# GNN and four transformer layers on one core: the aggregation of six graph heads as three fp32r products instead of one fp32 product

### What does this kernel compute?

```python
h = (x @ W).reshape(n, H, C)                       # features, 256 x 768 a head
e = leaky_relu(alpha_s[src] + alpha_d[dst], 0.2)   # alpha_s, alpha_d from h
e = exp(e - segment_max(e, dst)[dst])
alpha = e / (segment_sum(e, dst)[dst] + 1e-16)
out = segment_sum(h[src] * alpha, dst) + b         # aggregation, then elu
...
h2 = elu(out) @ W2                                 # second layer, summed over the heads
x = x + gat(h2) + b2
```

### Which lines change?

For heads 1 to 6 the features and the turned weights are split into high and low fp32r parts and `aggregate` does three fp32r matmuls (`split3`) for each fp32 one. Heads 0 and 7, and the second layer, keep fp32.

- ScalarE: `h_high` is new, one copy of 128 x 1536 a head into `even_hi` or `odd_hi`; the eviction of the turned weights now writes the high part `gpT_hi`.
- VectorE: `h_low` is new, one subtraction of 128 x 1536 a head, and `graph_pT_low`, one of 128 x 512, which reads the bank and `gpT_hi`.
- Memory: `h_lo` lies on `h_nat` (the subtraction is in place), `odd_hi` on `x1`, `gpT_last` on `b2_sb`, and buffers of the start on `prod` and what follows it. `gpT_hi` and `gpT_lo` have one buffer where `gpT` had two.
- The add of `b2` to `res` moves from the end of the graph heads to head 2 on VectorE. ScalarE's hardware loop over heads becomes unrolled code.

The changes to semaphore declarations, to callers of `graph_pT`, and to the second layer's use of `gpT_last` are left out of the diff here; the helper `split3` was there before and is unchanged: `a_hi*b_hi`, `a_hi*b_lo`, `a_lo*b_hi` into one bank.

```diff
@@ -105,6 +105,8 @@
         hid_hi = sb("hid_hi", [P, KC + 1, N], F32R)
         hid_lo = sb("hid_lo", [P, KC + 1, N], F32R)
         res = sb("res", [P, NB, D])
+        with ExitStack() as hctx:
+            odd_hi = hctx.enter_context(nc.sbuf_tensor("odd_hi", [P, NB, D], F32R))
         x1 = sb("x1", [P, NB, D])
         ident = sb("ident", [P, P])
         rs_in = sb("rs_in", [P, NB])
...
@@ -123,14 +125,21 @@
             def gsb(name, shape, dt=F32):
                 return gctx.enter_context(nc.sbuf_tensor(name, shape, dt))
 
+            with ExitStack() as hctx:
+                h_lo = hctx.enter_context(nc.sbuf_tensor("h_lo", [P, 2, NB, D], F32R))
             h_nat = gsb("h_nat", [P, 2, NB, D])
+            h_hi = (gsb("even_hi", [P, NB, D], F32R), odd_hi)
             av = gsb("av", [P, 2, D])
             b2_sb = gsb("b2_sb", [P, D])
             count = gsb("count", [P, NB, N])
             mask = gsb("mask", [P, NB, N])
             z_sb = gsb("z_sb", [P, NB, N])
             e_sb = gsb("e_sb", [P, NB, N])
-            gpT = gsb("gpT", [P, 2, NB, N])
+            with ExitStack() as hctx:
+                gpT_first = hctx.enter_context(nc.sbuf_tensor("gpT_first", [P, NB, N], F32))
+            gpT_hi = gsb("gpT_hi", [P, NB, N], F32R)
+            gpT_lo = gsb("gpT_lo", [P, NB, N], F32R)
+            gpT_last = b2_sb[:, 0:NB * N].rearrange("p (b n) -> p b n", b=NB)
             elu = gsb("elu", [P, 3, 2, 2, N])
             elu_y, elu_m, elu_g = elu[:, 0], elu[:, 1], elu[:, 2]
 
...
@@ -139,6 +148,15 @@
                                 elu[:, 1].rearrange("p b c n -> p (b c n)"),
                                 elu[:, 2].rearrange("p b c n -> p (b c n)"),
                                 x1[:, :, :].rearrange("p b n -> p (b n)"))]
+            with ExitStack() as hctx:
+                def early(name, shape, dt=F32):
+                    return hctx.enter_context(nc.sbuf_tensor(name, shape, dt))
+
+                buckets = early("buckets", [NBUCKET, REL])
+                rel_sb = early("rel_sb", [NBUCKET, H])
+                dist = early("dist", [H, REL])
+                idx_i = early("idx_i", [P, 2, EC], I32)
+                zeros = early("zeros", [P, 512], BF16)
             prod = gsb("prod", [P, 2 * NB, HALF])
             apart = gsb("apart", [P, 2 * NB, 2])
             alpha = gsb("alpha", [P, 2, NB])
...
@@ -466,9 +483,21 @@
                     nc.scalar.activation(z_sb[:, b, :], e_sb[:, b, :], ACT.Exp, scale=-1.0,
                                          bias=gmax[:, b:b + 1]).then_inc(gexp_ready, 1)
 
-            def graph_pT(i, buf):
+            def graph_pT(i):
+
                 act.wait_ge(gpT_full, i + 1)
-                nc.scalar.activation(gpT[:, buf], halves(7), ACT.Copy).then_inc(gpT_ready, 1)
+                if i == GH - 1:
+                    act.wait_ge(b2_added, NB)
+                if i in (0, GH - 1):
+                    nc.scalar.activation(gpT_last if i else gpT_first[:, :, :], halves(7), ACT.Copy)\
+                        .then_inc(gpT_ready, 1)
+                else:
+                    nc.scalar.activation(gpT_hi[:, :, :], halves(7), ACT.Copy).then_inc(gpT_hi_ready, 1)
+
+            def h_high(i):
+
+                act.wait_ge(h_ready, i * 4 + 4)
+                nc.scalar.activation(h_hi[i % 2][:, :, :], h_nat[:, i % 2], ACT.Copy).then_inc(h_hi_ready, 1)
 
             def elu_bias(i, p, banks=(6, 7, 6)):
                 act.wait_ge(agg_full, i * 3 + (p + 1))
...
@@ -589,14 +620,15 @@
                     h_copy(i + 2, 3, i * 4 + 4, u, 5)
                     split(i + 2, 0)
                     split(i + 2, 1)
-                    graph_pT(i + 1, 1 - u)
-
-            head_pair(0, first=True)
-            with act.Fori(1, (GH - 2) // 2) as it:
+                    graph_pT(i + 1)
+                    if i + 2 < GH - 1:
+                        h_high(i + 2)
+
+            for it in range(GH // 2 - 1):
                 head_pair(it)
             row_spread(GH - 1)
             graph_exp(GH - 1)
-            elu_all(GH - 2, LAST_BANKS, between=lambda: graph_pT(GH - 1, 1))
+            elu_all(GH - 2, LAST_BANKS, between=lambda: graph_pT(GH - 1))
             elu_bias(GH - 1, 0, LAST_BANKS)
             elu_exp(GH - 1, 0)
             elu_bias(GH - 1, 1, LAST_BANKS)
...
@@ -850,6 +882,18 @@
                     ins = nc.vector.tensor_scalar(e_sb[:, b, :], e_sb[:, b, :], grec[:, b:b + 1], None,
                                                   ALU.mult)
                 ins.then_inc(gp_ready, 1)
+
+            def graph_pT_low(i):
+
+                dve.wait_ge(gpT_hi_ready, i)
+                nc.vector.tensor_tensor(gpT_lo[:, :, :], halves(7), gpT_hi[:, :, :].bitcast(F32), ALU.subtract)\
+                    .then_inc(gpT_ready, 1)
+
+            def h_low(i):
+
+                dve.wait_ge(h_hi_ready, i)
+                nc.vector.tensor_tensor(h_lo[:, i % 2], h_nat[:, i % 2], h_hi[i % 2][:, :, :].bitcast(F32),
+                                        ALU.subtract).then_inc(h_lo_ready, 1)
 
             def elu_min(i, p):
                 dve.wait_ge(y_ready, i * 6 + (2 * p + 2))
...
@@ -945,11 +990,14 @@
                 for u in range(2):
                     i = it * 2 + u
                     elu_all(i, between=(lambda: alphas(1, 1, 1)) if i == 0 else None)
+                    if i == 0:
+                        h_low(1)
                     split(i * 4 + 6, 2)
                     graph_max(i + 1)
                     split(i * 4 + 7, 3)
                     graph_norm(i + 1)
                     alphas(i + 2, u, 0)
+                    graph_pT_low(i + 1)
                     if last and u == 1:
                         alphas(i + 2, u, 1)
                         split(i * 4 + 8, 0)
...
@@ -957,6 +1005,12 @@
                         split(i * 4 + 8, 0)
                         alphas(i + 2, u, 1)
                         split(i * 4 + 9, 1)
+                        h_low(i + 2)
+                    if i == 2:
+                        dve.wait_ge(small_loaded, 5 * 16)
+                        for b in range(NB):
+                            nc.vector.tensor_tensor(res[:, b, :], res[:, b, :], b2_sb[:, :], ALU.add)\
+                                .then_inc(b2_added, 1)
 
             for it in range(GH // 2 - 1):
                 head_pair(it, it == GH // 2 - 2)
...
@@ -976,10 +1030,6 @@
             elu_low(GH - 1, 2, act_hi, act_lo)
             split(GNN_SLABS - 1, 3)
             split_pos(0, 0)
-            dve.wait_ge(small_loaded, 5 * 16)
-            for b in range(NB):
-                ins = nc.vector.tensor_tensor(res[:, b, :], res[:, b, :], b2_sb[:, :], ALU.add)
-            own.link(ins)
 
             dve.wait_ge(av_loaded, (GH + 1) * 16)
             for g in range(4):
...
@@ -1439,6 +1490,8 @@
             def aggregate(i, buf, banks=(6, 7, 6), between=None):
 
                 pe.wait_ge(gpT_ready, i + 1)
+                if 0 < i < GH - 1:
+                    pe.wait_ge(h_lo_ready, i)
                 for p in range(3):
                     if p == 2 and between is not None:
                         between()
...
@@ -1447,10 +1500,15 @@
                     if isinstance(i, int) and i == GH - 1:
                         pe.wait_ge(y_ready, i * 6 + (2 * p - 4))
                     for c in range(2):
+                        at = slice((2 * p + c) * P, (2 * p + c + 1) * P)
                         for s in range(NB):
-                            last = nc.tensor.matmul(halves(banks[p])[:, c, :],
-                                                    h_nat[:, buf, s, (2 * p + c) * P:(2 * p + c + 1) * P],
-                                                    gpT[:, buf, s, :], start=s == 0, stop=s == NB - 1)
+                            if 0 < i < GH - 1:
+                                last = split3(halves(banks[p])[:, c, :], h_hi[buf][:, s, at], h_lo[:, buf, s, at],
+                                              gpT_hi[:, s, :], gpT_lo[:, s, :], s == 0, s == NB - 1)
+                            else:
+                                last = nc.tensor.matmul(halves(banks[p])[:, c, :], h_nat[:, buf, s, at],
+                                                        gpT_last[:, s, :] if i else gpT_first[:, s, :],
+                                                        start=s == 0, stop=s == NB - 1)
                     last.then_inc(agg_full, 1)
 
             def second_features(i, rnd, r, last_head=False, between=None, hi=hid_hi, lo=hid_lo, late=None):
```

More of the change, by code:

```diff
@@ L148, in build @@
             srcrow = gsb("srcrow", [P, NB, P])
-            idx_i = gsb("idx_i", [P, 2, EC], I32)
             idx_b = gsb("idx_b", [P, EC, 2], BF16)
             iota_b = gsb("iota_b", [P, N, 2], BF16)
-            zeros = gsb("zeros", [P, 512], BF16)
             minus_mean = gsb("minus_mean", [P, 1])
             shift = gsb("shift", [P, 1])
-            buckets = gsb("buckets", [NBUCKET, REL])
-            rel_sb = gsb("rel_sb", [NBUCKET, H])
```

(18 more changed lines are left out.)

### What did one profiled run look like?

One profiled execution on the slowest core, in us unless ns is written; L12 is line 12 of the kernel. 1 busy time (PEld: TensorE's weight loads), 2 busy tenths in 40 slices (PEclk: granted clock), 3 DMA queues, 4 the chain that ended last, 5 costly groups with the idle time before them and its releaser, 6 DMA issues.

```text
span 671.0 us, 11273 instructions
## 1 busy us (share of the span) xinstructions
PE 656.2 (98%) x4324; PEld 612.8 (91%) x4324; DVE 495.4 (74%) x1188; ACT 388.7 (58%) x702; POOL 20.3 (3%) x34
## 2 busy tenths in 40 slices
PE   8998999999999999999999999999999999999996
PEld 6998999999999999889888998889998889988896
DVE  6998859586777877878675787648696757876486
ACT  5335654647474747346674866557576647666471
POOL 3000000000000000020000000000000000000000
PEclk9999999999999999999999999999999999999999
DMA  8735445373726333345441244304553521533001
GB/s 333 297 118 189 148 181 207 127 263 117 271 85 251 141 119 142 142 171 212 151 169 70 75 158 143 141 19 142 212 212 122 200 74 45 188 142 142 19 1 47
DMA packets 15411, 100.34 MB, mean 150 GB/s; under 512 B 2517, under 2 KB 3201, under 8 KB 6273
## 3 DMA queue, kind: packets, MB, share of 16 engines
q1 hardware_dynamic: 12320, 89.18, 36.6%
q0 software_dynamic: 1936, 9.86, 3.8%
q10 hardware_dynamic: 1104, 0.61, 0.3%
HBM read 98.83 MB, written 0.81 MB: 148 GB/s over the span
## 4 chain that ended last, share of the span: by engine, by line
PE 76%; DVE 11%; ACT 7%; issue 4%; DMA 1%; POOL 0%; SPq 0%; DVEq 0%; POOLq 0%; ACTq 0%
PE bank L1327 15%; PE bank L1329 14%; PE bank L1328 14%; PE bank L1346 4%; PE bank L1451 4%; PE bank L1351 4%; PE bank L1348 4%; PE bank L1576 4%; PE bank L1603 4%; DVE w_lo L762 3%; PE bank L1589 3%; ACT w_hi L428 2%; PE bank L1385 1%; PE bank L1371 1%; DMA raw<-in_slabs 1%
## 5 line engine op out<-in xcount | busy, mean ns | idle before, releaser
L428 ACT ACTIVATE w_hi<-raw 128x2304 fp32r<-128x2304 f32 (+3 forms) x77 | 154.8, 2031 | 13.1 <-PE bank L1351 7.4
L762 DVE TENSOR_TENSOR w_lo<-raw,w_hi 128x2304 fp32r<-128x2304 f32 (+3 forms) x57 | 136.6, 2400 | 13.4 <-ACT w_hi L428 11.6
L1327 PE MATMUL bank<-w_hi,act_hi 128*128 128x384 f32 x306 | 105.1, 344 | 0.9 <-DVE act_lo L786 0.7
L1329 PE MATMUL bank<-w_hi,act_lo 128*128 128x384 f32 x306 | 102.4, 335 | 0.0
L1328 PE MATMUL bank<-w_lo,act_hi 128*128 128x384 f32 x306 | 102.3, 334 | 0.0
L1327 PE MATMUL bank<-act_hi,w_hi 128*128 128x256 f32 x336 | 97.8, 291 | 0.0
L1328 PE MATMUL bank<-act_lo,w_hi 128*128 128x256 f32 x336 | 94.9, 282 | 0.0
L1329 PE MATMUL bank<-act_hi,w_lo 128*128 128x256 f32 x336 | 94.8, 282 | 0.0
L1327 PEld LDWEIGHTS bank<-act_hi,w_hi 128*128 128x128 f32 x336 | 64.1, 191 | 2.9 <-issue 2.9
L633 ACT ACTIVATE prob<-prob,nmax 128x256 f32<-128x256 f32 x96 | 47.6, 497 | 30.9 <-DVE nmax L1083 30.9
L1328 PEld LDWEIGHTS bank<-act_lo,w_hi 128*128 128x128 f32 x336 | 64.2, 191 | 0.0
(11 more groups left out here) (199 smaller groups left out, 1202.2 us busy)
## 6 DMA issues: line engine op xcount, KB each, us to landing
raw<-in_slabs SPq DMA_DIRECT2D x71, 1152.0 KB, 5.2
av<-in_avec POOLq DMA_DIRECT2D x8, 768.0 KB, 4.4
bias<-dist_dram POOLq DMA_DIRECT2D x1, 2304.0 KB, 9.5
raw<-in_slabs SPq DMA_DIRECT2D x2, 672.0 KB, 3.9
raw<-in_slabs SPq DMA_DIRECT2D x2, 576.0 KB, 7.4
res<-in_x SPq DMA_DIRECT2D x2, 384.0 KB, 3.7
av<-in_a POOLq DMA_DIRECT2D x1, 768.0 KB, 4.4
out<-v_nat SPq DMA_DIRECT2D x4, 192.0 KB, 1.9
```

What stands on the lines that cost most here:

```text
L428: nc.scalar.activation(w_hi[0:rows, r, 0:n], raw[0:rows, r, 0:n], ACT.Copy)\
L762: nc.vector.tensor_tensor(w_lo[0:rows, r, 0:n], raw[0:rows, r, 0:n], w_hi[0:rows, r, 0:n].bitcast(F32), ALU.subtract)\
L1327: nc.tensor.matmul(to, a_hi, b_hi, start=start, stop=False)
L1329: return nc.tensor.matmul(to, a_lo, b_hi, start=False, stop=stop)
```

### How long did it take before?

| what | value |
|---|---|
| time, median of 3 runs | 671.86 us (671.73 to 672.35) |
| profiled execution: its own time, its span | 672.67 us, 671.0 us |
| TensorE matmuls (PE) | 656.2 us busy, 98% |
| VectorE (DVE) | 495.4 us busy, 74% |
| ScalarE (ACT) | 388.7 us busy, 58% |
| chain that ended last, by engine | PE 76%, DVE 11%, ACT 7%, issue 4%, DMA 1% |
| granted clock of TensorE, mean | 0.998 |

### What was predicted before the run?

The prediction took TensorE to bound the kernel where the change acts: 671.9 us, plus 20.6 us for six heads' aggregations, less 0.3 us for the moved add of b2, gave 692.2 us, range 689.0 to 695.0.

### Did it help?

Slower: a run takes 1.2% more time than it did.

The changed kernel takes 680.11 us (median; 679.39 to 682.49) against 671.81 us: ratio 1.0123, 95% interval 1.0111 to 1.0135. It is 8.3 us slower, where 20.3 us slower was forecast.

A forecast was written before the change was run, and what follows sets the result against it.

The forecast's parts named there:

- TensorE is the bound, so the aggregation's price passes straight into the time: Nearly one head, 100 to 128 us: every chain piece a matmul, aggregation 18.5%, so its TensorE change passes into the time.
- 72 fp32r matmuls replace 24 fp32 ones, 0.36 us against 0.216 us each: Aggregation of a head on TensorE: 5.18 us becomes 8.61 us, 3.43 us more, and 20.6 us more over six heads.
- 0.120 us for an fp32r matmul of 256 columns: Price for the aggregation's fp32r matmuls, read from the attention stage: 26 distances in 3.11 us, 0.120 us each.
- The other engines' work stays hidden: VectorE's subtractions, about 1.7 and 0.6 us, and ScalarE's high copy, about 1.4 us, fit in what TensorE's longer head leaves.
- The moved add of b2 gains at most 0.3 us: Late chain: the 1.82 us add goes away, but second features' last matmuls end just behind it, so at most 0.3 us.

### Why was the prediction wrong, and the time 8.3 us longer?

**The measured outcome.** The change made the kernel 8.3 us slower (671.8 to 680.1 us), and the main cause is not the products on TensorE, which became cheaper, but a ring: a way from one head's event to the same event of the next head, here through VectorE, that became longer than TensorE's own work for a head. VectorE got three things in each head ahead of elu (the activation function behind the aggregation): a wait of 0.95 us for ScalarE's high part of the turned weights, the subtraction of its low part (0.69 us) and that of the low features (1.75 us). That is 3.4 us, and it had 2.3 us of idle time there. Its late elu holds up ScalarE, which evicts the first feature group only behind elu, and TensorE waits for that bank: 1.5 us a head in the view of waits, 1.75 us from start to start, against 0.87 us gained in the aggregation. The period of a head became the length of this ring, 31.75 us in place of 30.85 us. Putting only this VectorE work into the kernel before, with its fp32 products, gave the same 31.75 us and 678.5 us in all; the changed kernel with the add of `b2` put back at the end took 678.7 us, so this add made 1.4 us of the loss. Moving one of the three, the subtraction of the low features, behind elu took the time to 672.8 us. With that, the eviction moved ahead of the end of elu and the add of b2 put back at the tail, a head took 29.99 us and the kernel 669.3 us.

**"TensorE is the bound, so the aggregation's price passes straight into the time": right for the kernel before, wrong after.** After the change the period did not depend on how long the aggregation took: it was 31.75 us with an aggregation of 4.31 us (the changed kernel) and with one of 5.18 us (the kernel before with VectorE's new work alone).

**"72 fp32r matmuls replace 24 fp32 ones, 0.36 us against 0.216 us each": wrong, and this is the step that set the size.** The 24 were records of the trace, not products of the program (the description of the kernel before, too, calls them 24 matmuls). The loop of `aggregate` has 3 x 2 x 2 = 12 products; each fp32 one shows as two records of 0.216 us, 0.43 us together. Split into three they are 36. The trace after has 36 in 4.31 us, so the aggregation got 0.87 us cheaper, where 3.43 us dearer was forecast; over six heads 5.2 us less, not 20.6 us more. Three fp32r matmuls, 0.36 us, do cost less than one fp32 product, 0.43 us; the forecast set them against half of one.

**"0.120 us for an fp32r matmul of 256 columns": right.** 4.31 us over 36 is 0.120 us, as read from another stage.

**"The other engines' work stays hidden": wrong.** The durations were right (1.75, 0.69 and 1.48 us measured for 1.7, 0.6 and 1.4 forecast). The Trainium skill (VectorE: DVE Perf Modes, the section on the TRN2 errata) gives (N + 151) / 0.96 ns for an fp32 addition of two tensors of N elements; worked out for 1536 elements that is an estimate of 1757 ns, and the trace has 1750 ns for this subtraction. What was wrong is the argument that they fit into what TensorE's longer head leaves. TensorE's work for a head did not get longer. And the argument compares sums of busy time, by which there is room even after: VectorE is busy for 25.3 of 31.7 us (116.79 to 148.53 us). What counts is whether the work stands on the way from one event to the next, and it stood between the turned weights and elu. The wait for the high part was left out altogether.

**"The moved add of b2 gains at most 0.3 us": wrong in sign.** In VectorE's turn for head 2, ahead of the next elu, it made one head 1.7 us longer, and putting it back at the tail gave that back (31.76 in place of 33.48 us; 680.1 to 678.7 us in all), while the stretch from the last heads' aggregation to the second layer's stayed as it was (42.01 us with the add in head 2, 42.08 us with it at the tail).

The errors had opposite signs. The wrong count made the forecast 25.8 us too high; the ring and the moved add, which it put at nothing and at a gain, made it too low, by difference 13.8 us. That the direction came out right was luck: by its own sum, with the right number of matmuls, it would have said 671.9 - 5.2 - 0.3 = 666.4 us, faster.

What is left over: head 5 is longer still (33.1 us, and 31.4 us with all three moves, where the other heads took 29.99 us; 31.1 us before). TensorE waits 0.9 us at its end for the row of head 7, and 0.7 us in the aggregation of head 6 for head 7's weights. The kernel before with VectorE's new work alone has the first of these waits too, 0.9 us, and 33.12 us for head 5, so that one comes from VectorE's work; which part of the work makes it is open, and so is the cause of the second.

### What carries over to other kernels?

Count the products in the program's loops and compare with the records before a price per record is multiplied: an fp32 matmul can be two records. When TensorE is full and work is handed to a helper engine, don't compare busy shares; follow the way from the helper's new input to the matmul that waits for it, with each engine's program order, and look for a ring from head to head. When a faster step gives a slower kernel, put the new helper work into the old kernel alone: if the period is the same, the step itself is acquitted, and moving the work behind the link that others wait for may make the gain show.

### What did the runs show of the hardware?

An fp32 matmul of 128 x 128 by 256 columns, two records of 0.216 us, cost 0.43 us at a granted clock of 1.00 (2.4 GHz), and three fp32r matmuls of the same shape 0.36 us, 0.120 us each: three fp32r products are 17% cheaper than one fp32 product. The Trainium skill (Perfetto Trace Analysis, Engine Utilization) halves TensorE's rate for the low-high form of fp32; this case's trace has that rate for each of the two records, 0.216 us or about two cycles a column, while the product as a whole takes about four, 0.43 us. In the records' own durations the comparison comes out the wrong way (two of 379 ns against three of 283 ns); it takes the distances between starts.

Two more figures. A matmul of 384 columns in fp32r follows the last after 0.17 us at a granted clock of 1.00, and after 0.32 us in a stretch with 0.52. And behind a wait of TensorE the second matmul started 0.25 us after the first in place of 0.17 us (at 129 us in the changed kernel and in the kernel before with VectorE's work), so a wait cost 0.08 us beyond the late start itself.
